# A four-stage hybrid layer on 8 cores: epilogues and signs spread over the next unit, another order in the last projection group, first FFN's loads behind the transposes

## The diff under test

The epilogue of an FFN unit is cut into parts, given out over the steps of the unit after it. ScalarE's signs are given out one by one, four steps apart, instead of six in a row at the end of a group. In the last projection group two s=1 units of two tiles come first, then the four s=0 units, then the other s=1 tiles; the small steps H begin with the second unit, and the next FFN takes the s=1 tiles first. Its normalised rows go through another buffer, lnc. The loads of the first FFN's weights wait for the transposes to land, and four signs are done ahead of the last layer norm of the convolution stage.

```diff
+    g.lnc = at("lnc", 9 * 8192, [128, D], BF16)
...
-    for s, tiles in ((0, (0, 1)), (0, (2, 3)), (0, (4, 5)), (0, (6, 7)), (1, (0, 1)), (1, (2, 3)), (1, (4, 5, 6, 7))):
+    for s, tiles in ((1, (0, 1)), (1, (2, 3)), (0, (0, 1)), (0, (2, 3)), (0, (4, 5)), (0, (6, 7)), (1, (4, 5, 6, 7))):
...
+def group_sign(n, k, units):
+
+    after = n + 1 == len(units) or units[n + 1][0] != units[n][0]
+    gr, r = divmod(k - 14, 4)
+    if after and r == 0 and 0 <= gr < 6:
+        return gr + 2
+    if n and units[n - 1][0] != units[n][0]:
+        gr, r = divmod(k + 8 * len(units[n - 1][1]) - 14, 4)
+        if r == 0 and 0 <= gr < 6:
+            return gr + 2
+    return None
...
         if m == 0:
             e.wait_ge(g.s_rs[0], 128 * 5)
-            e.wait_ge(g.s_ln, 62)
+            for h in range(2):
+                e.wait_ge(g.s_tr[h], 16 * 31)
...
         if m == 6:
             e.wait_ge(g.s_rs[1], 128 * 6)
-            e.wait_ge(g.s_ln, 64)
+            for h in range(2):
+                e.wait_ge(g.s_tr[h], 16 * 32)
...
-    ln2(15)
...
+    for m in range(4):
+        sign1(m)
+    ln2(15)
...
-    for m in range(8):
-        sign1(m)
     e.wait_ge(g.s_cv, 128)
     for u, b in enumerate(U[0][2]):
         osc_evict(u, b, b)
+    for m in range(4, 8):
+        sign1(m)
...
+            gr = group_sign(n, k, U)
+            if gr and 8 * (mog + (1 if last and k < 8 * len(tiles) and k >= 14 else 0)) < 128:
+                sign1(8 * (mog + (1 if last and k >= 14 else 0)) + gr)
...
-            if last:
-                for gr in range(2, 8):
-                    sign1(m + gr)
...
+    def parts_in_step(units, n, M0, k):
+
+        total = (4 if M0 == 0 else 3) * len(units[n][1])
+        steps = 4 * len(units[n + 1][1])
+        lo, hi = -(-total * k // steps), -(-total * (k + 1) // steps)
+        epilogue_parts(units, n, M0, lo, hi)
...
+        for k in range(8 * len(tiles)):
+            if second and og < 7:
                 first_half_piece(H)
                 H += 1
...
+            if n and k < 4 * len(tiles):
+                parts_in_step(U, n - 1, 0, k)
+            if n == 1 and k % 2 == 1 and k < 8:
+                in_scale(15, g.act[15], k - 1, 7)
+                in_scale(15, g.act[15], k, 7)
...
-        for u, b in enumerate(banks):
-            ffn_epilogue(M + u, 0, og, b, tiles[u])
...
+        if n in (27, 28):
+            for gr in range(4):
+                weight_sum(7, 4 * (n - 27) + gr)
...
+        if n >= 29:
+            per = 8 if s == 1 else 2
+            for k in range(per * len(tiles)):
                 second_piece(H)
                 H += 1
...
+                if n >= 30 and k < 4 and (k % 2 or n < 34):
+                    if k % 2 == 0:
+                        proj_add(n - 1, k // 2)
+                    else:
+                        proj_stats(n - 1, k // 2)
...
+            if n and k < 4 * len(tiles):
+                parts_in_step(V, n - 1, 256, k)
+    epilogue_parts(V, len(V) - 1, 256, 0, 12)
```

More of the change, by code:

```diff
@@ L339, in tile2, with var4_count @@
     h, t = divmod(j, 8)
-    s, p = divmod(t, 4)
-    return s, 4 * h + p
+    u, p = divmod(t, 4)
+    return 1 - u, 4 * h + p
 def region2(j):
     s, P = tile2(j)
-    return 2 * P + 1 - s
+    return 2 * P + s
+def var4_count(j):
+    return j + 1 if j < 8 else j + 5 if j < 12 else j - 3
+def group_sign(n, k, units):
[8 more added lines that the diff above has]
+    return None
 def slot2(m):
@@ L370, in r_index @@
         if og == 7:
-            return og, (2 * k if k < 8 else 2 * (k - 8) + 1)
+            return og, (2 * (k - 4) if 4 <= k < 12 else 2 * (k if k < 4 else k - 8) + 1)
         return og, (2 * k + 1 if k < 8 else 2 * (k - 8))
@@ L383, in store_index @@
     if og == 7:
-        return 128 + 16 * og + 8 * s + P
+        return 128 + 16 * og + (P + 4 if s == 0 else P if P < 4 else P + 8)
     return 128 + 16 * og + 8 * (1 - s) + P
@@ L746, in normalise_quarter @@
         e.wait_ge(sems[q % 2], 16 * (q // 2 + 1))
-        e.activation(g.lnb[:, c * 1024:(c + 1) * 1024], rq[q % 2][:], AF.Identity,
+        rows = g.lnc if 16 <= w < 24 else g.lnb
+        e.activation(rows[:, c * 1024:(c + 1) * 1024], rq[q % 2][:], AF.Identity,
                      bias=g.lnst[:, o + 4:o + 5], scale=g.lnst[:, o + 3:o + 4]).then_inc(done, 1)
@@ L795, in act_prog @@
             mog += 1
-        if mog < 16:
-            m = 8 * mog
-            if last:
-                for gr in range(2, 8):
-                    sign1(m + gr)
-            elif mog < 15 and (n == 1 if n < 3 else tiles[0] % 8 == 0):
-                for gr in range(2):
-                    sign1(m + 8 + gr)
+        if not last and mog < 15 and (n == 1 if n < 3 else tiles[0] % 8 == 0):
+            for gr in range(2):
+                sign1(8 * mog + 8 + gr)
     e.wait_ge(g.s_acc, 120)
@@ L845, in second_piece @@
                 if off == -6:
-                    rstd(g.s_var4, j + 1, 8 * j, g.lnst, None)
+                    rstd(g.s_var4, var4_count(j), 8 * j, g.lnst, None)
                     for c in range(4):
@@ L872, in second_piece @@
             load_half(1, 2 * P2 + s2, 0, g.s_rh2)
-    e.wait_ge(g.s_acc, 128 + 112 + 8)
+    e.wait_ge(g.s_acc, 128 + 96 + 8)
     e.wait_ge(g.s_wfp, 49)
@@ L877, in act_prog @@
     for q in range(2):
-        load_quarter(q, 1, 0, g.rq2, g.s_rq2)
+        load_quarter(q, 1, 1, g.rq2, g.s_rq2)
     for H in range(64):
@@ L894, in act_prog @@
                 sign2((H - 46) // 4)
+            if last and mog == 0 and k in (2, 6):
+                sign2(8 + k // 4)
+            gr = group_sign(n, k, V)
+            if gr and 8 * (mog + (1 if last and k >= 14 else 0)) < 128:
+                sign2(8 * (mog + (1 if last and k >= 14 else 0)) + gr)
             if k == 4 * len(tiles) and nxt:
@@ L901, in act_prog @@
             mog += 1
[L902 to L909, removed]
+        if not last and 0 < mog < 15 and tiles[0] % 8 == 0:
+            for gr in range(2):
+                sign2(8 * mog + 8 + gr)
 def dve_prog(e, g):
@@ L1088, in evict_t, with ffn_epilogue, epilogue_parts @@
         e.tensor_copy(dst[:, b * 1024:(b + 1) * 1024], bfv(g, bank, 0, 1024)).then_inc(g.s_te[n % 2], 1)
-    def ffn_epilogue(M, M0, og, b, tile):
+    def ffn_epilogue(part, M, M0, og, b, tile):
         r = g.rch[M % 4]
[L1092 to L1100, removed]
+        if part == 0:
+            e.wait_ge(g.s_rl[M % 4], 16 * (M // 4 + 1))
+            e.wait_ge(g.s_bias, 16 * (M // 8 + 1 if M0 == 0 else (M - M0) // 8 + 17))
+            e.tensor_add(r[:], r[:], g.bias_b[:]).then_inc(g.s_bu, 1)
+        if part == 1:
+            e.wait_ge(g.s_acc, M + 1)
+            e.wait_ge(g.s_oe, M + 1 - M0 // 2)
+            step(e.tensor_mul(PB[b][:], PB[b][:], g.osc[b][:]))
+        if part == 2:
+            e.wait_ge(g.s_bu, M + 1 - M0 // 2)
+            e.tensor_add(r[:], r[:], PB[b][:]).then_inc(g.s_ep, 1)
+        if part == 3:
             e.wait_ge(g.s_ep, M + 1)
             e.bn_stats(g.st6[:, tile * 48 + 6 * og:tile * 48 + 6 * og + 6], r[:]).then_inc(g.s_bn, 1)
+            if og == 7:
+                aggregate(tile, 8 * tile, g.s_bn, M + 1, g.s_var3)
+    def epilogue_parts(units, n, M0, lo, hi):
+        og, tiles, banks = units[n]
+        parts = 4 if M0 == 0 else 3
+        for p in range(max(lo, 0), min(hi, parts * len(tiles))):
+            u, part = divmod(p, parts)
+            ffn_epilogue(part, M0 + chunks_until(units, n) + u, M0, og, banks[u], tiles[u])
+    def parts_in_step(units, n, M0, k):
[3 more added lines that the diff above has]
+        epilogue_parts(units, n, M0, lo, hi)
     def pair_difference(q):
@@ L1126, in dve_prog @@
             route_norm(15)
[L1127 to L1131, removed]
+        p = n - (len(U) - 4)
+        for k in range(8 * len(tiles)):
+            if second and og < 7:
                 first_half_piece(H)
                 H += 1
[L1134 to L1138, removed]
+            if n and k < 4 * len(tiles):
[3 more added lines that the diff above has]
+                in_scale(15, g.act[15], k, 7)
+            if k == 4 * len(tiles) and 0 <= p < 3:
+                for u, b in enumerate(U[n + 1][2]):
+                    e.wait_ge(g.s_osc, M + 2 + u + 1)
+                    e.tensor_copy(g.osc[b][:], PB[b][:]).then_inc(g.s_oe, 1)
         if p >= 2:
@@ L1142, in dve_prog @@
                     evict_t(4 * i + b, g.act[i], b, TB1[b % 2])
-        for u, b in enumerate(banks):
-            ffn_epilogue(M + u, 0, og, b, tiles[u])
-        if og == 7:
-            for u, i in enumerate(tiles):
-                aggregate(i, 8 * i, g.s_bn, M + len(tiles), g.s_var3)
         if p >= 2:
             pair_difference(p + 2)
+    epilogue_parts(U, len(U) - 1, 0, 0, 8)
     for i in range(12, 16):
@@ L1200, in weight_sum, with proj_add @@
         e.wait_ge(g.s_ws, 8 * og + gr + 1)
-    def proj_epilogue(M, og, b, i):
+    def proj_add(n, u):
+        M = 128 + chunks_until(W, n) + u
         r = g.rch[M % 4]
```

(49 more changed lines are left out.)

## The program it belongs to

```python
x = x + conv(layernorm(x))      # along the 4096 columns of each row, kernel K from a state-space model, + D*x
x = x + ffn(layernorm(x))
x = x + attn(layernorm(x))      # sequence axis of length 2: token s=0 sees itself, s=1 sees both
x = x + ffn(layernorm(x))
def ffn(x):
    routing = softmax(x @ gate_w.T)                  # 8 experts
    return x * (routing @ in_scale) @ sign(W).T * (routing @ out_scale) + bias
# x: (2, 8192, 4096); W: 4096 x 4096
```

## Where the time went without the edit

| | us |
|---|---|
| time, median of 2 runs | 4495.95 |
| profiled execution | 4487.41 |
| its span, slowest core (3) | 4485.9 |
| TensorE busy, in the span | 3999.1 (89%) |
| VectorE / ScalarE busy | 1738.9 / 1029.2 |
| TensorE busy, 700 to 850 | 107.15 of 150 |
| 850 to 1000 (first FFN begins) | 130.47 of 150 |
| 1000 to 1500 | 492.89 of 500 |
| 1500 to 1950 (first FFN ends) | 413.07 of 450 |
| 3200 to 3400 (last projection group) | 114.85 of 200 |
| 3500 to 4000 (second FFN, first half) | 459.76 of 500 |
| 4000 to 4300 | 300.00 of 300 |

### Profiler output for the unedited kernel

One profiled execution on the slowest core, in us unless ns is written; L12 is line 12 of the kernel. 1 busy time (PEld: TensorE's weight loads), 2 busy tenths in 40 slices (PEclk: granted clock), 3 DMA queues, 4 the chain that ended last, 5 costly groups with the idle time before them and its releaser, 6 DMA issues.

```text
span 4485.9 us, 56260 instructions; the slowest of 8 cores (4468.3 to 4485.9 us)
## 1 busy us (share of the span) xinstructions
PE 3999.1 (89%) x20156; PEld 1809.8 (40%) x20156; DVE 1738.9 (39%) x2749; ACT 1029.2 (23%) x1084; POOL 234.9 (5%) x449
## 2 busy tenths in 40 slices
PE   2399999689999999799999999999766999999999
PEld 0044444234444444344444444444333444444444
DVE  3466666233334444400222234454623333322222
ACT  0122222233333443310000000000033433333331
POOL 0000000000000000000000000000000000000000
PEclk9999999799999999899999999999888999999999
DMA  2066665466666887744444456767544757566664
GB/s 77 17 156 168 168 168 150 92 135 149 151 152 172 201 188 169 195 76 75 76 75 76 75 102 149 183 153 181 156 138 113 174 135 172 132 140 155 151 150 108
DMA packets 370037, 611.63 MB, mean 136 GB/s; under 512 B 159943, under 2 KB 160072, under 8 KB 367592
## 3 DMA queue, kind: packets, MB, share of 16 engines
q0 software_dynamic: 62736, 226.78, 30.1%
q1 hardware_dynamic: 272728, 314.15, 23.6%
q10 hardware_dynamic: 34304, 67.12, 4.8%
HBM read 666.78 MB, written 134.36 MB: 179 GB/s over the span
## 4 chain that ended last, share of the span: by engine, by line
PE 76%; DVE 10%; DMA 7%; issue 4%; ACT 2%; SPq 1%; DVEq 0%; ACTq 0%
PE PB L1366 38%; PE PB L1443 17%; PE PB L1557 9%; PE PB L1334 5%; DMA rq<-r_scr 3%; DVE st L1017 2%; DMA r_scr<-rch 2%; PE PB L1316 1%; DVE xb L1042 1%; PE PB L1354 1%; DMA rch<-r_scr 1%; PE PB L1380 1%; ACT lnb L747 1%; DVE xb L1045 1%; DVE act L1068 1%
## 5 line engine op out<-in xcount | busy, mean ns | idle before, releaser
L1366 PE MATMUL PB<-ring,act 128*128 128x512 bf16 x8192 | 1850.7, 385 | 21.3 <-ACT osc L711 18.8
L1366 PEld LDWEIGHTS PB<-ring,act 128*128 128x128 bf16 x8192 | 791.6, 99 | 995.8 <-issue 102.5
L1443 PE MATMUL PB<-act,wa 128*128 128x512 bf16 x3584 | 782.5, 380 | 3.7 <-DVE act L1107 3.7
L1443 PEld LDWEIGHTS PB<-act,wa 128*128 128x128 bf16 x3584 | 351.2, 98 | 427.9 <-issue 8.0
L1334 PE MATMUL PB<-ttoep,lnT 128*128 128x512 bf16 (+3 forms) x2304 | 496.0, 377 | 8.6 <-DMA lnT<-lnb 8.6
L1098 DVE TENSOR_TENSOR PB<-PB,osc 128x512 f32<-128x512 f32 x256 | 179.1, 700 | 760.8 <-PE PB L1366 712.9
L1557 PE MATMUL PB<-ring,act 128*128 128x512 bf16 x2048 | 463.1, 386 | 10.3 <-DVE rch L1206 10.1
L711 ACT CAST osc<-PB 128x512 bf16<-128x512 f32 x250 | 130.0, 596 | 947.1 <-PE PB L1354 945.5
L1334 PEld LDWEIGHTS PB<-ttoep,lnT 128*128 128x128 bf16 x2304 | 225.0, 101 | 273.8 <-issue 49.8
L1557 PEld LDWEIGHTS PB<-ring,act 128*128 128x128 bf16 x2048 | 200.2, 99 | 252.8 <-issue 27.4
L1068 DVE TENSOR_TENSOR act<-act,PB 128x512 bf16<-128x512 bf16 x256 | 170.0, 682 | 245.9 <-PE PB L1316 245.9
(11 more groups left out here) (164 smaller groups left out, 1917.6 us busy)
## 6 DMA issues: line engine op xcount, KB each, us to landing
ring<-wffn_pk POOLq DMA_DIRECT2D x256, 512.0 KB, 8.5
rch<-r_scr SPq DMA_DIRECT2D x384, 256.0 KB, 4.2
r_scr<-rch SPq DMA_DIRECT2D x256, 256.0 KB, 4.4
wa<-wqkv_pk POOLq DMA_DIRECT2D x112, 512.0 KB, 6.1
xb<-x_in SPq DMA_DIRECT2D x16, 2048.0 KB, 10.0
r_scr<-xb SPq DMA_DIRECT2D x128, 256.0 KB, 2.4
rh<-r_scr ACTq DMA_DIRECT2D x32, 1024.0 KB, 7.6
rq<-r_scr ACTq DMA_DIRECT2D x64, 512.0 KB, 4.3
```

The costliest lines, as they stand in the source:

```text
L1366: mm = e.matmul(PB[b][:], z[:, c * 128:(c + 1) * 128], g.ring[k][:, cc * 512:(cc + 1) * 512], start=(c == 0), stop=(c == CH - 1))
L1443: mm = e.matmul(PB[a_order(h, hp) % 6][:], g.wa[a_slot(n)][:, cc * 128:(cc + 1) * 128], mov, start=(c == 0), stop=(c == CH - 1))
```

## A guess before measuring

TensorE was taken to set the time over most of the span, with gains only in three gaps: 34 + 35 + 25 = 94 us off 4496, so 4402 us predicted, range 4365 to 4448.

## On the chip

The edit saved 2.2% of the run time.

The changed kernel takes 0.9776 of the time before, with a 95% interval of 0.9741 to 0.981: about 101 us less of the 4496. The interval reaches past 0.98, so the kernel is clearly faster, but whether by over 2% is not settled. The profiled execution took 4405.55 us.

A forecast was written before the change was run, and what follows sets the result against it.

The forecast's parts named there:

- The start of the first FFN: First FFN's start: faster transpose and signs off the path give 24 us, spread VectorE epilogues 10 us; together 34 us.
- the loads: First FFN's start: first four loads start some 15 us later and, queued at 8.5 us median, may set it near 828.
- VectorE's four epilogues ahead of the in-scales: First FFN, 895 to 907 us: spreading these epilogues, which run before the in-scales, gives 10 us.
- The last projection group: Last projection group: s=1 first fills TensorE's wait for eight weight sums with matmuls; worth about 35 us.
- the hole of TensorE: Last projection group: TensorE stops at 3184, does short s=0 units at 3228, goes on to s=1 rows only at 3262.
- the first normalised rows: Last projection group, s=1 first: TensorE waits for first rows to be stored, reloaded and normalised, until about 3225 us.
- each later tile keeps its latency of about 29 us: After the last projection group's first tile: the 29 us each following tile takes for reloading and routing stays.
- The first half of the second FFN: There, in-scales (22.6 us wait) and router (13.8 us) queue behind VectorE's epilogue batches; spreading gives back about 25 us.
- The way to the other side: Counter-case: late-freed banks and buffers grow the third gap by 30 us, short chunks double the second loss; about 4510 us.

## Looking back

### Why the prediction was right in its total, and where its terms were wrong

The main cause of the gain is that VectorE's FFN epilogues no longer come in one piece: with them whole again and all else as changed, the kernel took 0.9891 of the time before instead of 0.9776, so that 52 of the 101 us were gone. Behind it come holding the first FFN's loads back until the transposes have landed (18 us), the new order of the last projection group (25 us, less some 6 in the groups before it) and taking the signs off the path to the first FFN (15 us). The total gain was forecast as 94 us and measured as 101, but the three terms came out as 39, 25 and 50 us where 34, 35 and 25 were forecast, and two losses were not seen. That the total is so close is in part luck: one term was 10 us too high, one 25 too low, and losses that had no term took up much of the rest.

**The start of the first FFN: forecast 34, measured 39.** It was said that the transpose beside the first ring loads would go from 24.6 us to its usual length, that most of the signs would leave the path, and that the loads, some 15 us later and queued at 8.5 us each, would set a start near 828 us: 24 us. The start came 35 us earlier (850.1 to 815.3 in the median). The transpose took 5.0 us as forecast, and all eight signs, 14.5 us before, left the path. The step that failed is the loads. As the transpose landed so soon, they started 1.4 us later than before and not 15, and they landed at 795.6, 799.2, 802.9 and 806.3 on the core read, the first 7.9 us after its issue and the others about 3.6 us apart. So they did not set the start alone: the fourth load's sign ended at 808.26, and the statistics of the last convolution tile, for which the last layer norm waits as well, at 808.68. With the loads released early again and all else as changed, the transpose took 24.0 us and the start was 18 us later. The Trainium skill says, in "DMA: Bandwidth & Descriptors", section "Issuing engines are not separate DMA queues", that transfers issued from different engines run on the same 16 DMA engines and interleave. By that rule, the two runs agree: the same transpose is 24.0 us beside the loads and 5.0 ahead of them. The signs are another 15 of the 35: the start is at 848.9 with signs and loads both as before, and at 833.6 with the loads alone as before. The part of this term for VectorE's four epilogues ahead of the in-scales was 10 us and was mis-sized; it is 4 (93.6 us for the first 256 matmuls with whole epilogues, 89.3 with spread ones), as the parts of an epilogue now stand between the in-scales: the chain of waits of the changed kernel has three of them, from 863.76 to 865.93 us, ahead of the in-scale at 866.63.

**The last projection group: forecast 35, measured 25.** The step that failed is the hole of TensorE: it was said to stop at 3184 and to go on to the s=1 rows only at 3262. That was read from the chain of waits, which leaves TensorE at 3184 because it follows stores and reloads of row chunks. TensorE itself does 64 more matmuls, to about 3200.7, as its own list shows, and is back at the s=1 rows at 3244.4. The real hole was 27.3 us, not over 40. The other end was off as well: the first normalised rows were put at about 3225, and they came 49.5 us after the start of those 64 matmuls, which is 3236 in the time of the kernel before. The mechanism held: with s=1 first the 27.3 us wait for the weight sums is gone, and one of 13.9 us for the first normalised tile takes part of it back. With the order alone changed (with its buffer and four weight sums one unit earlier), the group took 160.7 us instead of 186.3. That each later tile keeps its latency of about 29 us held as well, as far as the stretch behind shows it: from the first transpose to the second FFN's first matmul it is 132 us before and 131 after on the core read.

**The first half of the second FFN: forecast 25, measured 50.** The cause was named rightly, in-scales and router behind VectorE's batches of epilogues; the term was put at half of what it measured. I took 36.4 us of waits from the rows and let a third remain, and left out what idling costs in clock. All waits for VectorE went, 43.8 us from 3468 us on, and TensorE's busy time for the same matmuls fell by 16.7 us more, as its granted clock rose from 0.96 to 0.99. With the epilogues whole again, and all else as changed, 35.3 us of the waits came back, the clock fell to 0.95, and the stage took 634.8 us instead of 579.5. The Trainium skill, "TensorE: Matmul & The Clock Gate", section "What's actually happening", says that TensorE's clock is gated to one of two rates, half or full, by how busy it has been. By that rule, the trace agrees in direction: the mean of the stretch is higher where the idle time before matmuls is less.

**What was not seen.** Spreading the signs was given no term. It costs 16 us: ScalarE works in order, and a sign given out late stands behind a normalise step that waits for its reload, about 21 us long in one place. TensorE waited 11.3 us and 6.6 us for such signs; with the signs in batches again both waits were gone, and the two FFN stages were 16 us shorter. Second, projection groups 0 to 6 take 524.4 us instead of 518.3, and 523.2 to 529.3 in all four further runs, which all have the new order of the last group. The loss is in the short s=0 units, where TensorE waits longer for VectorE to free a bank: all such waits in these groups are 29.6 us instead of 24.9 on the core read. Why they grew stays open.

**The way to the other side.** It was argued that spread epilogues would free banks and row buffers too late and that the short chunks would hold up the small steps, for 4510 us. (That sum doesn't come out: 4496 less 34, plus 30 and plus a second loss of 35 is 4527.) TensorE's waits for row chunks in the last group are 6.5 us after and 5.3 before, and the stage with spread epilogues is the one that gained most. Neither happened at a size that these stages show.

### What to carry to other kernels

When one engine's batch of epilogues sits in an in-order list ahead of short steps that TensorE waits for, hand the batch out between the steps; count the gain as all the waits for that engine plus what the clock gives back, here 17 us on 44. Do not do so with work that TensorE needs by a deadline and that can fall behind a step that waits for a DMA: the signs in batches were 16 us better here than four steps apart. Read how long an engine really stands still from its own list or its waits, not from where the chain of waits leaves it.

### What the runs showed of the hardware

- A transposing DMA of 128 x 2048 bf16, 4.8 us in the median, took 24.6 and 24.0 us when six ring loads of 512 KB each (bytes as written) were issued right behind it, in the kernel before and in the changed one with its loads early again, and 5.0 us when the loads were held back until it had landed. To leave them together cost 18 us at the start of the next stage.
- Held back, the six loads were issued within 3.2 us. The first landed 7.9 us after its issue and the next three 3.4 to 3.7 us apart, though a ring load of the FFN has a median of 8.5 us from issue to landing: queued loads overlap, and their median must not be multiplied.
- In the first half of the second FFN a granted clock that was 0.03 higher in the mean (0.99 against 0.96) went with 16.7 us less of TensorE's busy time, 461.5 against 478.2, for the same matmuls.
